# Weight slices 4 to 7 of an attention layer, split into two parts by transfers

### What does this kernel compute?

```python
x = einsum('bct,bcd->bdt', x, weights[conditions])          # hidden states, hs
q = rope(hs @ Wq.T); k = rope(hs @ Wk.T)                    # 16 heads of 128
v = hs @ Wv.T;       g = hs @ Wg.T
s = clip(hs @ Ws1.T @ Ws2.T + bs2); z = cumlogsumexp(s)     # 64 slots a head
ok = exp(-z) * (masked(q k^T) @ exp(s)); qv = softmax(ok)
o = masked((qv * exp(-z)) @ exp(s)^T) @ v
out = rmsnorm(o) * silu(g) @ Wo.T
```

### What does the change do?

Slices 4 to 7 are no longer loaded by SyncE. GpSimd issues a transfer from HBM straight into the high buffer, whose type is fp32r, so that it rounds on the way (`rounded`). ScalarE writes the negative of the whole slice into the low buffer (`negated`), and a second transfer from HBM adds the slice to it (`summed`). Both halves of these slices are used split; the subtractions and roundings of their second halves go. Other loads move up in SyncE's order.

```diff
+SUMMED = range(LEAD, ATT_SLICES)
@@ sync
-        for n in range(1, RING):
+        for n in range(1, LEAD):
             load(n)
         sp.dma_start(m.wo[:, :, :], a["wo"]).then_inc(wo_in, 16)
-        load(RING)
-        load(RING + 1)
         for to, of in zip(m.terns_raw, ("w1", "w3", "w2")):
             sp.dma_start(to[:, :, :], a[of]).then_inc(tern_in, 16)
-        for n in range(RING + 2, SLICES):
+        for n in range(ATT_SLICES, SLICES):
             load(n)
@@ gpsimd
+        def rounded(n):
+            if n >= RING:
+                pe_done = 2 * ORDER[n - RING][1] + 2
+                pool.wait_ge(x2_mm, pe_done)
+            if n > LEAD:
+                pool.wait_ge(w_rounded, 16 * (n - LEAD))
+            pool.dma_start(w_hi[:, n % RING, :], a["w_slices"][n, :, :]).then_inc(w_rounded, 16)
+
+        def summed(n):
+            pool.wait_ge(w_negated, n - LEAD + 1)
+            if n > LEAD:
+                pool.wait_ge(w_summed, 16 * (n - LEAD))
+            pool.dma_start(w_lo[:, n % RING, :], a["w_slices"][n, :, :], accum_op=ALU.add).then_inc(w_summed, 16)
@@ gpsimd, ahead of the loop
         pool.wait_ge(s2_second, 2)
+        rounded(LEAD)
         low(1)
         rotate(2)
@@ gpsimd, in the loop
             if two:
                 slots_low(i + 2)
+            if LEAD + i in SUMMED:
+                summed(LEAD + i)
+            if LEAD + i + 2 in SUMMED:
+                rounded(LEAD + i + 2)
             if now:
                 norm(i)
             if i + 1 + FIRST < TURNS:
                 rotate(i + 1 + FIRST)
-            low(LEAD + i)
+            if LEAD + i not in SUMMED:
+                low(LEAD + i)
@@ tensor
-            if kind == 0:
-                pe.wait_ge(w_in[n % RING], 16 * (n // RING + 1))
+            if n in SUMMED:
+                pe.wait_ge(w_summed, 16 * (n - LEAD + 1))
+            elif kind == 0:
+                pe.wait_ge(w_in[n % RING], 16 * loads_of(n))
@@ tensor, quarter (and the same in project)
-            pairs = ((w_hi, hs_hi), (w_hi, hs_lo), (w_lo, hs_hi)) if kind else ((w_raw, hs_f),)
+            whole = kind == 0 and ORDER.index(("qk", q)) not in SUMMED
+            pairs = ((w_raw, hs_f),) if whole else ((w_hi, hs_hi), (w_hi, hs_lo), (w_lo, hs_hi))
@@ scalar
+        def negated(n):
+            act.wait_ge(w_rounded, 16 * (n - LEAD + 1))
+            act.activation(w_lo[:, n % RING, :], w_hi[:, n % RING, :].bitcast(F32), ACT.Copy, scale=-1.0).then_inc(w_negated, 1)
@@ scalar, in the loop
             if now:
-                w_high(LEAD + i, 1)
+                if LEAD + i not in SUMMED:
+                    w_high(LEAD + i, 1)
                 square(i)
...
             if one:
                 g_t(i + 1)
+            if LEAD + i + 1 in SUMMED:
+                negated(LEAD + i + 1)
```

More of the change, by code:

```diff
@@ L59, with loads_of @@
 MLP_FROM = ATT_SLICES - 2
+SUMMED = range(LEAD, ATT_SLICES)
+def loads_of(n):
+    return len([k for k in range(n % RING, n + 1, RING) if k not in SUMMED])
 SPLITS = [(n, 1) for n in range(LEAD)]
 for _i in range(STEPS):
-    SPLITS.append((LEAD + _i, 1))
+    if LEAD + _i not in SUMMED:
+        SPLITS.append((LEAD + _i, 1))
     if ATT_SLICES <= MLP_FROM + _i < SLICES:
@@ L255, in attention0 @@
     w_first, w_low_a, w_low_b = sem("w_first"), sem("w_low_a"), sem("w_low_b")
+    w_rounded, w_negated, w_summed = sem("w_rounded"), sem("w_negated"), sem("w_summed")
     s2_second, hsT_mm, hs_second, uT_mm, uT_ev, turned_half = [
@@ L430, in project @@
             slot = slot_of("vg", q)
-            pairs = ((hs_hi, w_hi), (hs_lo, w_hi), (hs_hi, w_lo)) if kind else ((hs_f, w_raw),)
+            whole = kind == 0 and ORDER.index(("vg", q)) not in SUMMED
+            pairs = ((hs_f, w_raw),) if whole else ((hs_hi, w_hi), (hs_lo, w_hi), (hs_hi, w_lo))
             terms = [(c, h, w) for c in range(KD) for h, w in pairs]
@@ L631, in w_high @@
             else:
-                act.wait_ge(w_in[n % RING], 16 * (n // RING + 1))
+                act.wait_ge(w_in[n % RING], 16 * loads_of(n))
             act.activation(high(n, half), raw(n, half), ACT.Copy).then_inc(w_first, 1)
+        def negated(n):
+            act.wait_ge(w_rounded, 16 * (n - LEAD + 1))
+            act.activation(w_lo[:, n % RING, :], w_hi[:, n % RING, :].bitcast(F32), ACT.Copy, scale=-1.0).then_inc(w_negated, 1)
         def v_out(i):
@@ L1077, in f_down @@
             q.then_inc(dn_mm, 1)
-        for done, slices in zip(l0.w_low, (SLICES - ATT_SLICES + 2, SLICES - 2)):
+        for done, slices in zip(l0.w_low, (SLICES - ATT_SLICES + 2, SLICES - 2 - len(SUMMED))):
             pe.wait_ge(done, slices)
```

### Where does the old version spend its time?

The page is one execution under the profiler, slowest core; times in us unless marked ns, Lnnn a source line. Parts: engine busy times, 40 slices in busy tenths (PEclk is TensorE's granted clock), DMA queues, the critical chain, the costliest instruction groups (busy, mean ns, idle before and its releaser), DMA issues.

```text
span 230.0 us, 5332 instructions; the slowest of 8 cores (223.4 to 230.0 us)
## 1 busy us (share of the span) xinstructions
PE 203.3 (88%) x2197; PEld 163.7 (71%) x2201; DVE 146.8 (64%) x267; ACT 94.5 (41%) x190; POOL 106.4 (46%) x104
## 2 busy tenths in 40 slices
PE   7697979989999999797979699999787989797994
PEld 2577667757978879485758479998686768693852
DVE  0148968676659596969694347998574276523392
ACT  2163242617163554746555124131295223322372
POOL 4125983956487777765576701874163500000000
PEclk9899888998899999999999999999999999659799
DMA  6599999991135005140000076973000000000001
GB/s 134 165 368 298 349 318 276 317 334 53 23 162 172 14 0 182 34 164 0 3 3 0 1 250 163 351 207 117 0 0 3 0 1 6 3 6 0 0 0 46
DMA packets 6327, 26.02 MB, mean 113 GB/s; under 512 B 752, under 2 KB 2752, under 8 KB 4512
## 3 DMA queue, kind: packets, MB, share of 16 engines
q1 hardware_dynamic: 5312, 23.19, 31.3%
q0 software_dynamic: 704, 2.13, 3.1%
q10 hardware_dynamic: 288, 0.37, 0.6%
HBM read 25.42 MB, written 0.26 MB: 112 GB/s over the span
## 4 chain that ended last, share of the span: by engine, by line
PE 63%; DVE 13%; POOL 9%; issue 7%; ACT 5%; DMA 2%; POOLq 0%; DVEq 0%
PE banks L1015 11%; PE banks L423 10%; PE banks L435 6%; PE banks L526 3%; PE banks L118 3%; PE banks L473 3%; PE banks L556 2%; POOL rstd L345 2%; POOL w_lo L319 2%; PE banks L496 2%; PE banks L1403 2%; PE banks L1360 2%; PE banks L1684 2%; PE banks L1417 2%; POOL es_lo L336 1%
## 5 line engine op out<-in xcount | busy, mean ns | idle before, releaser
L319 POOL TENSOR_TENSOR w_lo<-w_lo_raw,w_hi 128x1024 fp32r<-128x1024 f32 x11 | 26.4, 2402 | 0.1
L633 ACT ACTIVATE w_hi<-w_lo_raw 128x1024 fp32r<-128x1024 f32 x18 | 18.9, 1049 | 1.1 <-DMA w_lo_raw<-in_w_slices 1.1
L118 PE MATMUL banks<-zeros 128*128 128x512 bf16 x57 | 16.6, 435 | 1.6 <-POOL zeros L304 1.3
L998 POOL DMA_INDIRECT we_own<-in_we,expert_rows x8 | 10.6, 1325 | 14.2 <-DMA w1r<-in_w1i 12.1
L526 PE MATMUL banks<-ogT_s,wo 128*128 128x128 f32 x128 | 17.0, 279 | 0.0
L330 POOL TENSOR_TENSOR turned<-turn_x1c,turn_x2s 128x512 f32<-128x512 f32 x7 | 9.1, 1300 | 15.1 <-DVE turn_x2s L757 15.1
L526 PEld LDWEIGHTS banks<-ogT_s,wo 128*128 128x128 f32 x128 | 15.6, 194 | 0.6 <-ACT ogT_s L625 0.5
L435 PE MATMUL banks<-w_lo_raw,hs_f 128*128 128x512 f32 x32 | 16.1, 625 | 0.0
L423 PE MATMUL banks<-hs_f,w_lo_raw 128*128 128x256 f32 x64 | 15.2, 384 | 0.0
L780 DVE RECIPROCAL enz<-banks 128x128 f32<-128x128 f32 x16 | 15.0, 945 | 0.0
L625 ACT ACTIVATE ogT_s<-banks,gn_half 128x512 f32<-128x512 f32 x8 | 5.5, 687 | 20.8 <-PE banks L473 20.8
(11 more groups left out here) (259 smaller groups left out, 602.5 us busy)
## 6 DMA issues: line engine op xcount, KB each, us to landing
w_lo_raw<-in_w_slices SPq DMA_DIRECT2D x12, 1024.0 KB, 8.4
tern_raw<-in_w SPq DMA_DIRECT2D x3, 768.0 KB, 11.1
wo<-in_wo SPq DMA_DIRECT2D x1, 2048.0 KB, 24.5
wo<-in_att_w SPq DMA_DIRECT2D x1, 1536.0 KB
w1r<-in_w1i SPq DMA_DIRECT2D x1, 1408.0 KB, 9.4
w_lo_raw<-in_w_slices SPq DMA_DIRECT2D x2, 512.0 KB, 5.7
w2r<-in_w2i SPq DMA_DIRECT2D x1, 704.0 KB, 4.4
v_s<-in_ws2b SPq DMA_DIRECT2D x1, 384.0 KB, 5.4
```

The source lines that it names most:

```text
L118: pe.matmul(bank, m.zeros[:, 0:P], m.zeros[:, :], start=True, stop=True)
L319: pool.tensor_tensor(low_part(n, 1), raw(n, 1), high(n, 1).bitcast(F32), ALU.subtract).then_inc(w_low_b, 1)
L633: act.activation(high(n, half), raw(n, half), ACT.Copy).then_inc(w_first, 1)
L998: pool.indirect_dma_start(m.we[:, b, :], None, a["we"], bass.IndirectOffsetOnAxis(ap=m.expert_row[:, b:b + 1], axis=0)).then_inc(experts_i ...
```

### What were the times without the change?

| | |
|---|---|
| time, median of 3 runs | 232.61 us (229.07 to 233.14) |
| the profiled execution | 231.82 us, span 230.0 us |
| TensorE matmuls busy | 203.3 us, 88% |
| GpSimd busy | 106.4 us, 46% |
| ScalarE busy | 94.5 us, 41% |
| GpSimd's subtractions (L319) | 11, of 2,402 ns each |
| ScalarE's half roundings (L633) | 18, of 1,049 ns each |
| hardware queue | 23.19 MB |
| software queue (issued by GpSimd) | 2.13 MB |
| HBM read | 25.42 MB |

### What happened to the run time?

The kernel now needs 7.6% more time.

The changed kernel takes 248.86 us (median of 4, 247.03 to 254.71) against 232.88 us (median of 4, 229.07 to 238.97): a ratio of 1.076, 95% interval 1.062 to 1.091. It is slower by 15 to 16 us, beyond the forecast range.

The account below looks back on a forecast made before the run. The prediction took TensorE to set the pace around the change, with later waits for the chain through VectorE, ScalarE and GpSimd. About 2 us off and 2 to 5 us on, from runs of 229 to 233, gave 232 us, range 227 to 241.

Parts of the forecast that it names:

- the supply: Attention loop: eight chained transfers, with waits inside the in-order streams of ScalarE and GpSimd, replace subtractions and roundings; 2 to 5 us on.
- the second rounding land into ScalarE's gap from 45.3 to 48.66: Second rounding lands near 45 to 47; a negation of about 2 us must fit ScalarE's gap; 1 to 3 us lost.
- landing near 36: First rounding, issued near 27.5, lands near 36 if each transfer takes 8.4 us.
- each transfer takes what a slice took before, 8.4 us: Assumption for the eight chained transfers: each lands in 8.4 us, as a slice's load did before.
- the first sum costs 1 to 2 us: First adding transfer leaves near 45 while other loads fill the engines, must land for the projection near 55; 1 to 2 us more.
- later steps have idle DMA engines and room of about a step: Attention loop after the first adding transfer: DMA engines idle and about a step of room; no further loss was counted.
- TensorE saves 1.5 to 2 us: Six projections turn from whole to split, 2.0 us, slice 5's half quarters some 0.2; not all counts, so 1.5 to 2 off.
- The strongest way to slower: Casting and adding transfers take 15 us each; ScalarE and GpSimd stand still 2 to 4 us in each of steps 0 to 3; 241 us.

### Why was the prediction wrong?

The forecast was 232 us, between 227 and 241; measured were 248.86 us, 7.6% above the kernel before, where 38% stood on slower by over 2%.

**The main cause** is that the landings of the rounding and adding transfers stand on the path of engines that run in order. With the same eight transfers issued about a step of the loop earlier (9 to 25 us on the clock) and each rounding free to start before the one ahead of it had landed, undisturbed cores took 231.5 to 232.1 us instead of 241.4 (226.4 before). The landings were no shorter than in the changed kernel (medians of 13.9 and 10.7 us on one such core, against 13.0 and 9.9), but TensorE no longer waited for a transfer in its loop. So lateness is 9 to 10 of the 15 us. Some 3 more lie behind the changed code, as told below.

- *That the supply is the danger* was right, and so was one of the two places, the first sum ahead of its projection. The other was named one slice too late: the forecast had the second rounding land into ScalarE's gap from 45.3 to 48.66, and 1 to 3 us lost there. But the second rounding landed in 6.9 us and its negation waited for nothing. The loss was at the first rounding: ScalarE stood 6.0 us for it, and the first pT_s came at 40.09 instead of 37.16, 2.9 us later. The forecast's own landing near 36, plus about 2 us of negation, already ran past 37.16. So it is luck that the size fits.
- *That each transfer takes what a slice took before, 8.4 us* is the step that failed first. On the slowest core the first rounding took 11.4 us, the first sum 13.6, the third 10.7 (all eight: 6.9 to 15.5). Two things make them long. The DMA engines are shared: they were 0.97 busy while the first rounding was on its way, and with the other large loads held back it landed within 5.3 us, on a core that took 10.9 without that. (Held back, those loads met a later rounding, which then took 16.5 us, so the time fell by only 4 us.) And adding is dear: four additions of 1 MB held the 16 DMA engines for 22.4 us, four plain writes for 12.0. With the additions turned into writes, which gives wrong values but the same counts and sizes, undisturbed cores took 234.6 us, 6.8 less. The Trainium skill, on the page "DMA: Bandwidth & Descriptors", section "Rules for kernel authors", says that an accumulating transfer reads its destination and writes it later; the trace agrees as far as it shows 1.9 times the engine time for the same bytes. The fit that the Trainium skill gives on the same page, section "Anatomy of one DMA — SWDGE (gpsimd) path", is 2.0 us plus the bytes at 436 GB/s, an estimate of 4.4 us for 1 MB; here the shortest landing of each core, with the other large loads held back, was 5.0 to 6.4 us, and in the changed kernel the medians were 13.0 and 9.9.
- *That the first sum costs 1 to 2 us* was too small by a factor of three or more: TensorE waited 4.9 us, and the next twelve matmuls ran at half the clock, 2.4 us more. That step of the loop grew by 5.9 us. (On four of the cores this wait was only 1.4 to 1.7 us, on four 4.6 to 5.0.)
- *That later steps have idle DMA engines and room of about a step* was wrong. The third sum was issued at 81.6 us, since it stands inside GpSimd's step behind that step's own inputs, and TensorE asked for it at 89.4. The room was 8 us for a transfer of 10.7, and the engines, 0.32 and 0.19 busy there before, were 0.99 and 0.97 busy; between issue and landing of that sum the transfers of GpSimd held them for 54% and the other loads for 24%. The wait of 3.0 us and the slow clock made that step 3.8 us longer. Taking the busy share from the profile of before, for a stretch into which the change itself puts transfers of 1 MB one after the other, was the mistake.
- *That TensorE saves 1.5 to 2 us* has its rate right (six matmuls at 0.23 us apart, 1.39 us against 1.72), but no saving was seen: with the split products alone the loop took 79.6 us as before, since TensorE then waited for GpSimd's low parts (1.7 us) and for es_lo (1.0 us more).
- *What the prediction didn't have at all* is a loss behind the changed code. The stages after the first attention took 98.9 us instead of 95.7 (medians of the cores). The split adds 20 matmuls to TensorE's program; later gaps of TensorE that nothing in the profile explains then fall 20 matmuls earlier, a further one comes up in front of the turning of w2r, and the granted clock is at half for 8 us or more in that stretch on all eight cores; before it was so for about 10 us on two cores and for about 3 us on two more. The kernel before with only 20 tiny matmuls of zeros added showed the same gaps, the same fall of the clock on all cores and 98.9 us there.

The strongest way to slower that was named, transfers of 15 us, was close in the landings: the roundings had a median of 13.0 us and up to 15.5, the sums 9.9 and up to 13.6. Its 241 us were still 8 us short of the measured time.

What stays open: with the split products alone undisturbed cores took 231.9 us, with the 20 tiny matmuls alone 228.6, so some 3 us between the two are not accounted for. Why TensorE has those gaps, and why the clock falls after them on some cores and not on others, no run shows. Two things point at the loading of instructions, without proving it: in this stretch the gaps stand exactly 128 matmuls apart, with and without the added ones, and one packet of the queue that brings instructions (16 KB) lies between each two of them (seen on one core each before, with the 20 alone, and in the changed kernel); that queue moved 17 packets before and 18 in every kernel that has the 20 matmuls. The chips differed between the runs, and 9 to 10 us of lateness and 3 us behind the loop leave some 2 of the 15 us open. With the transfers issued earlier TensorE still waited 5.4 us for GpSimd's es_lo (2.6 before), while GpSimd stood 11.4 us behind landings; that this is the rest is not shown.

### What carries over to other kernels?

A transfer that replaces compute has to be issued one landing ahead of its reader, counted from where its issue stands in an in-order program and with the landing time under the load that the change itself makes (here medians of 10 and 13 us and up to 15.5 for 1 MB, not 5 or 8). Count an adding transfer as nearly two plain ones for the DMA engines. And read the stages behind a change too: a few more TensorE instructions can move its gaps and the clock in code that nobody touched.

### What did the runs show of the hardware that was not expected?

- Adding 1 MB from HBM into a buffer cost the 16 DMA engines 1.9 times what writing it did: 22.4 against 12.0 us for four. Rounding to fp32r on the way showed no such price: those 12.0 us for 4.2 MB are 350 GB/s, within the 276 to 368 GB/s of the plain loads before, in the slices of its page where the DMA engines were 90% busy or more.
- After TensorE had stood still for 4.9 us it ran at half the clock for about 6 us, after 3.0 us for about 3, so the wait was not the whole cost. Over the eight cores of the changed kernel all five waits for a sum of 3.0 to 5.0 us were followed by half the clock; of eleven of 1.3 to 2.5 us two were.
- Twenty matmuls of 64 columns, run while TensorE had nothing to do, moved its "issue" gaps in code some 70 us later by exactly twenty matmuls, and lengthened the part behind by 3.3 us (95.7 to 98.9, medians).
